# The expert stage rewritten: a transposed shared middle, the top four by eight largest, second-half gathers inside the expert loop, slot comparisons reading their numbers from PSUM

**Profiler page.** The page is one execution under the profiler, slowest core; times in us unless marked ns, Lnnn a source line. Parts: engine busy times, 40 slices in busy tenths (PEclk is TensorE's granted clock), DMA queues, the critical chain, the costliest instruction groups (busy, mean ns, idle before and its releaser), DMA issues. The chain is left out here.

```text
span 2008.4 us, 37184 instructions
## 1 busy us (share of the span) xinstructions
PE 1840.7 (92%) x12528; PEld 1644.7 (82%) x12528; DVE 1544.9 (77%) x3430; ACT 1323.3 (66%) x2678; POOL 1151.9 (57%) x842
## 2 busy tenths in 40 slices
PE   5999999999999999999999999964999999969971
PEld 4889988989899889898898899954899999965750
DVE  4788888888888888888888888877566666667815
ACT  2788887888888788888887887853455555542120
POOL 2778777877787778777777787621232323210061
PEclk8999999999999999999999999987999999989995
DMA  3687787887877878868778788640211111024075
GB/s 97 129 151 137 150 151 135 153 152 134 147 142 145 152 139 159 144 135 149 141 142 153 140 154 146 122 84 29 58 37 33 36 31 31 21 70 127 1 196 143
DMA packets 625377, 230.81 MB, mean 115 GB/s; under 512 B 576987, under 2 KB 597211, under 8 KB 625203
## 3 DMA queue, kind: packets, MB, share of 16 engines
q1 hardware_dynamic: 622131, 224.41, 56.7%
q0 software_dynamic: 3072, 4.20, 1.1%
HBM read 33.75 MB, written 10.49 MB: 22 GB/s over the span
## 5 line engine op out<-in xcount | busy, mean ns | idle before, releaser
L526 POOL TENSOR_TENSOR l_halves<-l_probs,l_halves 128x1024 f16<-128x1024 f32 (+7 forms) x384 | 603.6, 1579 | 212.6 <-ACT l_halves L702 210.4
L799 DVE TENSOR_REDUCE l_pT_lo<-l_turned 128x1024 fp32r<-128x1024 f16 (+1 forms) x320 | 349.7, 1106 | 39.0 <-PE PV L627 32.5
L714 ACT ACTIVATE l_pT_hi<-l_turned 128x1024 fp32r<-128x1024 f16 (+1 forms) x320 | 308.6, 970 | 67.6 <-PE PV L627 67.6
L702 ACT ACTIVATE l_halves<-l_probs 128x1024 f16<-128x1024 f32 (+7 forms) x384 | 307.5, 805 | 50.9 <-DMA l_turned<-l_halves 49.0
L625 PE MATMUL PV<-l_pT_hi,l_v_hi 128*128 128x256 f32 (+1 forms) x1152 | 324.1, 281 | 2.5 <-DVE l_a_lo L805 1.6
L626 PE MATMUL PV<-l_pT_lo,l_v_hi 128*128 128x256 f32 (+1 forms) x1152 | 325.8, 283 | 0.0
L627 PE MATMUL PV<-l_pT_hi,l_v_lo 128*128 128x256 f32 (+1 forms) x1152 | 324.8, 282 | 0.0
L777 DVE TENSOR_REDUCE l_part_max<-S 128x1 f32<-128x1024 f32 (+5 forms) x240 | 247.7, 1032 | 57.9 <-PE S L609 38.7
L693 ACT ACTIVATE l_probs<-S,l_neg_max 128x1024 f32<-128x1024 f32 (+5 forms) x240 | 229.8, 958 | 47.6 <-DVE l_neg_max L788 43.9
L625 PEld LDWEIGHTS PV<-l_pT_hi,l_v_hi 128*128 128x128 f32 x1152 | 221.0, 192 | 6.9 <-issue 2.1
L626 PEld LDWEIGHTS PV<-l_pT_lo,l_v_hi 128*128 128x128 f32 x1152 | 221.0, 192 | 3.3
(11 more groups left out here) (274 smaller groups left out, 5327.9 us busy)
## 6 DMA issues: line engine op xcount, KB each, us to landing
l_swapped<-l_crossed SPq DMA_DIRECT2D x256, 128.0 KB, 2.5
l_swapped<-in_wqkv SPq DMA_DIRECT2D x16, 384.0 KB, 3.3
l_turned<-l_halves SPq DMA_TRANSPOSE x384, 4.3
moe_wgu<-in_w_gu SPq DMA_DIRECT2D x16, 352.0 KB
routed<-moe_zeros SPq DMA_DIRECT2D x4, 1024.0 KB, 8.5
moe_y_routed<-routed SPq DMA_DIRECT2D x8, 512.0 KB, 7.3
l_late_hi<-l_v_hi SPq DMA_DIRECT2D x28, 128.0 KB, 2.3
l_late_lo<-l_v_lo SPq DMA_DIRECT2D x28, 128.0 KB, 2.4
```

The costliest lines, as they stand in the source:

```text
L526: pool.tensor_tensor(halves[:, n % HALVES, 0:m, 1, :], probs[:, n % 3, 0:m * P].rearrange("p (n c) -> p n c", c=P), halves[:, n % HALVES, ...
L702: act.activation(halves[:, n % HALVES, 0:m, 0, :], probs[:, n % 3, 0:m * P].rearrange("p (n c) -> p n c", c=P), ACT.Copy).then_inc(halved_ ...
L714: act.activation(pT_hi[:, CHUNKS.index((j, g)) % 2, 0:m, :], turned[:, SHARES.index((j, g // 2)) % 3, start:start + m, 0, :, :].rearrange( ...
L799: dve.tensor_reduce(pT_lo[:, CHUNKS.index((j, g)) % 2, 0:m, :], turned[:, SHARES.index((j, g // 2)) % 3, start:start + m, 1, :, :].rearran ...
```

**Starting point.**

| what | value |
|---|---|
| median of the runs | 2010.89 us |
| the profiled execution: its own time / its span | 2010.61 us / 2008.4 us |
| mean granted TensorE clock | 0.964 |
| PE / DVE / ACT / POOL busy over the span | 92% / 77% / 66% / 57% |
| 1780 to 1800 us: PE busy, clock | 10.98 of 20 us, 0.83 |
| 1800 to 1820 us: PE busy, clock | 16.03 of 20 us, 0.75 |
| 1860 to 1880 us: PE / DVE busy, clock | 20.00 / 18.32 of 20 us, 0.97 |
| 1940 to 1960 us: PE / DVE / POOL busy, clock | 16.63 / 4.58 / 13.61 of 20 us, 1.00 |
| 1980 to 2008 us: PE / DVE busy | 0.00 / 23.71 of 28 us |
| expert loop: copy of the turned gathered block (ACT), one | 382 ns |
| expert loop: wait of DVE for a free output buffer, in total | 30.4 us |
| reads of the scattered arrays, issue to landing, median | 7.3 us |
| last stores of the output, issue to landing, median | 3.2 us |

**Reference program.**

```python
# x: (2048, 256); E, K, I, IS, CAP = 16, 4, 176, 352, 128; all float32
scores = softmax(x @ gate_w.T)
topk_w, topk_i = top_k(scores, K)              # ties: the lower index first
topk_w = topk_w / (topk_w.sum(-1, keepdims=True) + 1e-20)
# rank of each (token, expert) pair among the pairs of its expert, in token order; rank >= CAP is dropped
buf[e, rank] = token; wbuf[e, rank] = weight
xg = xpad[buf]                                 # (E, CAP, 256)
mid = silu(xg @ w_gate[e]) * (xg @ w_up[e])    # (E, CAP, 176)
y.at[buf].add((mid @ w_down[e]) * wbuf[..., None])
shared = silu(x @ sw_gate) * (x @ sw_up) @ sw_down      # middle width 352
x = layernorm(x + y + shared)
```

**Modification.**

- The shared expert computes its middle already transposed: weights stationary, 512 tokens moving, in 12 units of four matmuls (spans of 128, 128 and 96 of the middle by four blocks of tokens). The transpositions and their copies are gone, and the down projection takes three matmuls a tile instead of four. Two down tiles stand ahead of the expert loop, three in its middle and eleven behind it.
- The gate's matmuls have xT stationary and write the logits tokens first.
- The top four come from the eight largest of each token (one `max` a tile), the fourth as threshold, and a scan that counts ties.
- The one-hot comparison reads its numbers 0 to 127 from PSUM, with four buffers. Tokens are found in two halves; nine one-hots are made during the shared expert, seven in the expert loop, and eight gathers are issued after the first half.
- In the expert loop each step does the up, turn and down parts first and the transposition of the next gathered block last. The loops are unrolled; rings are eight for weights and gathered blocks, four for outputs. Weights of eight experts are loaded during the norm stage; x_rows is stored from the expert stage's block.
- The final norm stage is inside the block: GpSimd adds the two scattered arrays in pairs of tiles, VectorE adds the sum to Y and makes the statistics, ScalarE normalises.

```diff
-    RING = 4
+    HOTS = 4
+    RING = 8
+    LATE = E // 2
+    EARLY = 5
+    SPANS = [(0, P), (P, P), (2 * P, INNER_S - 2 * P)]
+    UPS = [(c, j) for c in range(T // BANK) for j in range(len(SPANS))]
...
             sp.dma_start(sgu[:, :, :], sw_gu).then_inc(shared_in, 16)
...
+            for e in range(RING):
+                sp.dma_start(wgu[:, e, :, :], w_gu[e, :, :, :]).then_inc(weights_in[e], 16)
+                sp.dma_start(wdown[:, e, :, :], w_down[e, :, :, :]).then_inc(weights_in[e], 16)
...
+        numbers = S[:, 3, 0:P]
+        def shared_banks(n):
+            return (S[:, 0, :], S[:, 1, :]) if n % 2 == 0 else (TP[:, 0, :], TP[:, 1, :])
+        def shared_out(t):
+            return S[:, 2 if t < EARLY else t % 3, 0:D]
...
         def _(sp):
+            for c in range(GROUPS):
+                group = slice(PER * c, PER * (c + 1))
+                sp.dma_start(rows(x_rows)[:, group, :], Y[:, group, :]).then_inc(x_stored, 16)
...
         def _(pool):
-            pool.wait_ge(route, ROUTE["token"])
-            AHEAD = RING + 2
-            for e in range(AHEAD):
+            pool.wait_ge(route, ROUTE["token0"])
+            for e in range(LATE):
                 gather(e)
-            for e in range(E):
-                if e + AHEAD < E:
-                    gather(e + AHEAD)
+            pool.wait_ge(cleared, 16 * 2 * GROUPS)
+            for e in range(LATE - 3):
                 scatter(e)
+            pool.wait_ge(route, ROUTE["token1"])
+            ahead = LATE
+            for e in range(LATE - 3, E):
+                while ahead < E and ahead < LATE + 2 * (e - LATE + 4):
+                    gather(ahead)
+                    ahead += 1
+                scatter(e)
+            for c in range(GROUPS):
+                pool.wait_ge(y_in[c], 32)
+                for t in range(PER * c, PER * (c + 1), 2):
+                    pool.tensor_tensor(y_even[:, t:t + 2, :], y_even[:, t:t + 2, :], y_odd[:, t:t + 2, :], ALU.add).then_inc(paired, 1)
...
         def _(pe):
+            def shared_up(n):
+                c, j = UPS[n]
+                at_, wide = SPANS[j]
+                if n >= 2:
+                    pe.wait_ge(s_mixed, n - 1)
+                for half, bank in enumerate(shared_banks(n)):
                     for k in range(KT):
+                        last = pe.matmul(bank[0:wide, :], sgu[:, k, half * INNER_S + at_:half * INNER_S + at_ + wide],
+                                         xT[:, k, c * BANK:(c + 1) * BANK], start=(k == 0), stop=(k == KT - 1))
                 last.then_inc(s_up_done, 1)
+            def shared_down(t):
+                pe.wait_ge(s_mixed, len(UPS))
                 if t >= 1:
+                    pe.wait_ge(s_added, t if t < EARLY else t - 2)
+                for j, (_, wide) in enumerate(SPANS):
+                    last = pe.matmul(shared_out(t), s_mid[0:wide, j, t * P:(t + 1) * P], sdown[0:wide, j, :],
+                                     start=(j == 0), stop=(j == len(SPANS) - 1))
                 last.then_inc(s_down_done, 1)
...
+            def up(e):
+                pe.wait_ge(xgT_done, e + 1)
...
+            for t in range(TILES):
+                for k in range(KT):
+                    last = pe.matmul(PV[:, t * E:(t + 1) * E], xT[:, k, t * P:(t + 1) * P], gw[:, k, :], start=(k == 0), stop=(k == KT - 1))
...
+            INFOS = {5: (0, 1), 6: (2,), 7: (3,), 8: (4, 5), 9: (6, 7), 11: (8,)}
+            for n in range(len(UPS)):
+                shared_up(n)
+                if n == 2:
                     ranks()
+                for e in INFOS.get(n, ()):
+                    slot_info(e)
+            for t in range(2):
+                shared_down(t)
+            for s in range(E + 3):
+                for back, stage in ((1, up), (2, turn), (3, down)):
+                    if 0 <= s - back < E:
+                        stage(s - back)
+                if 1 <= s < LATE:
+                    slot_info(LATE + s)
+                if s == LATE:
+                    for t in range(2, EARLY):
+                        shared_down(t)
+                if s < E:
+                    x_turn(s)
+            for t in range(EARLY, TILES):
+                shared_down(t)
...
         def _(act):
+            act.activation(numbers, iota[:, :], ACT.Copy).then_inc(numbers_done, 1)
...
+            for s in range(E + 2):
+                for back, stage in ((1, up), (2, turn)):
+                    if 0 <= s - back < E:
+                        stage(s - back)
+                if s < E:
+                    x_turn(s)
+            for c in range(GROUPS):
...
+                act.wait_ge(offset_done, c + 1)
+                for t in range(PER * c, PER * (c + 1)):
+                    act.activation(Y[:, t, :], Y[:, t, :], ACT.Identity, bias=offset[:, t:t + 1], scale=rstd[:, t:t + 1]).then_inc(tile_ready, 1)
...
         def _(dve):
+            def one_hot(e):
+                if e >= HOTS:
+                    dve.wait_ge(info_done, e - HOTS + 1)
+                dve.tensor_tensor(onehot[:, e % HOTS, :, :], numbers.unsqueeze(1).to_broadcast([P, TILES, P]),
+                                  slot[:, :, e].unsqueeze(2).to_broadcast([P, TILES, P]), ALU.is_equal).then_inc(onehot_done, 1)
...
+            def weighted(e):
+                dve.wait_ge(down_done, e + 1)
+                if e >= 4:
+                    dve.wait_ge(added[e % 2], 16 * (e // 2 - 1))
+                dve.tensor_scalar(e_out[:, e % 4, :], TP[:, 2, 0:D], slot_gain[:, e:e + 1], None, ALU.mult).then_inc(out_done, 1)
...
+            for t in range(TILES):
+                last = dve.max(best[:, t, :], score[:, t, :])
+            routed_step("best", last)
+            shared_mid(0)
+            fourth = best[:, :, TOPK - 1:TOPK].to_broadcast(wide)
+            routed_step("above", dve.tensor_tensor(above[:, :, :], score[:, :, :], fourth, ALU.is_gt))
+            routed_step("level", dve.tensor_tensor(level[:, :, :], score[:, :, :], fourth, ALU.is_equal))
+            routed_step("wanted", dve.tensor_reduce(wanted[:, :], above[:, :, :], AX.X, ALU.add))
...
+            routed_step("chosen16", dve.tensor_copy(chosen16[:, :, :], chosen[:, :, :]))
+            shared_mid(1)
...
+            for n, more in ((3, 2), (4, 1), (5, 1), (6, 2), (7, 1), (8, 1), (9, 0), (10, 1), (11, 1)):
+                for _ in range(more):
+                    one_hot(hot)
+                    hot += 1
+                shared_mid(n)
+                if n == 9:
+                    tokens(0)
+            for t in range(2):
+                shared_add(t)
...
+                if s == LATE - 1:
+                    tokens(1)
+                if s == LATE:
+                    for t in range(2, EARLY):
+                        shared_add(t)
+            for t in range(EARLY, TILES):
+                shared_add(t)
```

More of the change, by code:

```diff
@@ L1398, in _, with expert_mix @@
             turn(HKV - 1, last=True)
-def expert_mix(nc, core, consts, gate_w, sw_gu, sw_down, w_gu, w_down, xT, x_rows, routed, meanwhile, afterwards):
-    Y, ident, S, TP, PV = core.Y, core.ident, core.S, core.TP, core.PV
+def expert_mix(nc, core, consts, gate_w, sw_gu, sw_down, w_gu, w_down, xT, x_rows, routed, out, meanwhile):
+    Y, S, TP, PV, ident = core.Y, core.S, core.TP, core.PV, core.ident
     HALF_I = INNER // 2
-    PIECES = INNER_S // HALF_I
-    RING = 4
+    INFO = 6
     NOWHERE = 4096.0
[L1410 to L1417, removed]
+    HOTS = 4
[4 more added lines that the diff above has]
+    UPS = [(c, j) for c in range(T // BANK) for j in range(len(SPANS))]
+    GROUPS, PER = 4, TILES // 4
+    EDGES = sorted({n * P for n in range(3)} | {n * HALF_I for n in range(INNER_S // HALF_I + 1)})
+    DOWN_PARTS = [(a // P, a % P, a // HALF_I, a % HALF_I, b - a) for a, b in zip(EDGES, EDGES[1:])]
     with ExitStack() as ctx:
@@ L1424, in sem @@
             return core.ctx.enter_context(nc.semaphore("moe_" + n))
[L1426 to L1429, removed]
+        iota, before, where = sb("iota", [P, P]), sb("before", [P, P]), sb("where", [P, 2, TILES])
+        before16, ones16 = sb("before16", [P, P], BF16), sb("ones16", [P, P], BF16)
+        gw = sb("gw", [P, KT, E])
+        sgu, sdown = sb("sgu", [P, KT, 2 * INNER_S]), sb("sdown", [P, len(SPANS), D])
         wgu, wdown = sb("wgu", [P, RING, KT, 2 * INNER]), sb("wdown", [HALF_I, RING, 2, D])
[L1431 to L1436, removed]
+        zeros = sb("zeros", [P, TILES // 4 * D])
+        best = sb("best", [P, TILES, 8])
+        total, total_inv, wanted, gain_sum, gain_inv = (sb(n, [P, TILES]) for n in ("total", "total_inv", "wanted", "gain_sum", "gain_inv"))
+        shifted, exps, score, above, level, count, going, chosen, gain, rest, slot = (sb(n, [P, TILES, E]) for n in (
+            "shifted", "exps", "score", "above", "level", "count", "going", "chosen", "gain", "rest", "slot"))
         chosen16, info = sb("chosen16", [P, TILES, E], BF16), sb("info", [P, TILES, E, INFO], BF16)
```

(171 more changed lines are left out.)

283 lines of the change are left out of this document (121 added, 162 removed).

**After the run.** The kernel now needs 1.6% less time.

The changed kernel takes 1977.5 us (median of four runs, 1975.8 to 1985.7) beside 2010.4 us: ratio 0.9839, 95% interval 0.9818 to 0.9860, so 33 us (28 to 37) less. The forecast was 1983 us.

What follows compares the result with a forecast made beforehand. Three successive stretches behind 1804 us with different limits, TensorE and VectorE both nearly full in the first; 33 + 3 - 6 + 2 = 32 us less, 28 kept for hand-overs, so 1983 us, range 1970 to 1997.

Steps and rivals of the forecast that it cites:

- From the gate to the first gather: 1817.8 to 1908.5 us, TensorE and VectorE both nearly full: TensorE's and VectorE's work shrinks, 90.7 us becomes about 58, 33 less.
- The shared middle's transpositions: Shared expert, ahead of the first gather: TensorE's transpositions (9.8 us) go, while up matmuls take about 47 us for 42.8.
- The idle 3.97 us ahead of the gate: Just before the gate: the wait for the x_rows store mostly goes, 3 us less.
- Reading the one-hot comparison's numbers from PSUM: VectorE's one-hots: reading from PSUM should cost the same per element; nine of 2.29 us instead of sixteen, about 21 us.
- The expert loop 6 us longer: 1908.5 to 1971.1 us: copy waits 10, searches 3.5, downs 4 enter; 5 of first gathers, about 6 of pacing go.
- The tail, 2 less: From 1971.1 us to the end: GpSimd and ScalarE take about 10 us of VectorE's work, eleven downs come first; 2 less.
- the 4 us held back for hand-overs: Whole kernel: 28 us kept of the 32 summed, for hand-overs in the unrolled stage that could not be priced.
- the 5 us of first gathers: Expert loop: gathers are early, so 5 us of first gathers was counted as leaving the loop.

**Why the forecast held, and where its terms were off.**

The kernel became 33 us faster because the stretch between the gate's logits and the transposition of the first expert's gathered tokens fell from 92.7 to 56.5 us. Its largest part is work that left the stretch: fourteen of the sixteen down tiles of the shared expert, at 1.73 us of TensorE a tile, 24 us. Putting eleven of them ahead of the experts again made the stretch 15.0 us longer, the tail behind the experts 0.5 us shorter and the kernel 12 us slower. Behind the loop they run while the last scatters end and the scattered arrays are read, as TensorE had nothing to do there before.

By TensorE's timeline the 36.2 us add up as estimates from its periods, the times from one start to the next: 24 for the downs moved, 2.6 for the transposed middle, 0.8 for two cheaper downs, 2.8 for seven slot searches moved, 5.4 for the bare wait on the first gather. That is 35.6. That it comes so near is in part luck, as this sum leaves out the waits for VectorE and the matmuls at a lower clock. These were 3.9 and 1.6 us in the stretch before and 4.2 and 2.9 after, where the first unit took 6.4 us for a usual 3.5.

The gain needed VectorE's relief too. With the old 16 x 16 comparisons back, the changed kernel's stretch is 10.2 us longer, since TensorE stands 8.7 us for the choice. With all sixteen one-hots ahead of the loop it is 8.3 longer in the one trace, though the whole time, 3 us more, is not separated from nothing. The new routing alone in the old kernel took 6.4 us off its stretch and 3 us off its time, and left TensorE full.

Point by point:

- *From the gate to the first gather 33 us less, to 58 us, as TensorE's work there shrinks.* The cause is right, the cut is not. The forecast let the first gather start behind all of TensorE's work, but the change issues it as soon as the first eight experts' tokens are found, 9.6 us before its data are used. So cut, the stretch is 44 us less (90.7 to 46.9), and the loop with its scatters 13 us longer (62.6 to 75.6) for 6 forecast. The two errors are mostly one moved boundary; cut on TensorE's events it is 36 less, to 56.5, and 7 more.
- *The shared middle's transpositions worth 9.8 us, its up matmuls 4 dearer, 6 us gained.* Mis-sized: with the middle computed and turned tile by tile again, the stretch is only 2.5 us longer. The 9.8 us was the busy time of pipelined matmuls, which overlap their neighbours. The period is 0.43 us a tile, 6.9 in all, and the up matmuls are 4.3 dearer by their periods, so 2.6 us remain.
- *The idle 3.97 us ahead of the gate, 3 less.* The gate starts 2.9 us earlier, but now takes 12.7 us instead of 10.8 with its transpositions: 64 weight loads of 128 columns for 16 moving ones. One microsecond stays. The forecast had no term for the gate. The length goes with the clock: from 1810 to 1820 us the granted clock was 0.50 here, and in two other traces of the same gate, at 0.62 and 0.63 there, it took 10.5 us.
- *Reading the one-hot comparison's numbers from PSUM costs the same.* It does, 2282 against 2287 ns.
- *The expert loop 6 us longer, as each up part waits for a copy, 10 us, and searches and downs come in.* TensorE waits 16 times 0.47 us for the copy, 7.6 us in all. By its periods the new order costs more, 0.73 us a step and 11.7 in all. But with the order put back the loop took 63.1 us for 62.1, because the second half's gathers then made TensorE wait 6.9 us, and the matmuls behind these waits ran some 4.7 us slower at a lower clock. So the term was about right as a cost, and not to be had back by the order alone. Mis-sized was what the old loop lost. Searches (2.8 us) and three downs (5.6) enter too, which with the copies is 20 us, and the loop grew by only 6.8. So some 13 us left it, of which 9.6 are waits of TensorE in the old timeline, mostly for output buffers, copies and weights; the forecast had 6.
- *The tail, 2 less.* It is 1.3 less. The first addition of routed outputs starts 14.7 us after the last expert's down, behind the eleven downs, for 13.9 before. From there to the end it is 25.5 us for 27.6. ScalarE scales and GpSimd adds, as forecast, but VectorE's additions, 418 ns each before, took up to 1483 while GpSimd added. Eight of them took 6.0 us for 2.9 without GpSimd beside them.

The sum of the terms was 32 us and the measured difference 33; the 4 us held back for hand-overs were not needed, and the time came out 5.5 us below the forecast, inside its range. The fit of the sum is luck in part. With the 5 us of first gathers counted to the stretch, the forecast has 38 less there, 11.5 more in the loop, 3 less at the gate and 2 less in the tail. Measured are 36.2, 6.8, 1.0 and 1.3: three terms together 4.5 us too good, and one 4.7 too bad.

What stays open: the sums of single undoings are not a division of the gain, as each was tried alone, and the differences below 5 us between variants rest on one trace each. No run put back the unrolled loops, the larger rings, the early weights or the final norm's place, and the 24 us for the downs are an estimate for fourteen tiles, of which eleven were moved back.

**What to carry over.**

When two engines are both near full in a stretch, look for work whose result is only needed at the end and move it to where its engine idles; price it at the period between starts, not at the busy sum of pipelined matmuls. A relief of the other engine alone shows up as that engine's idle time. And a wait taken out of a loop is worth only the distance to the next wait, here for the gathers.

**What the runs showed of the hardware.**

VectorE's additions of two SBUF tiles beside GpSimd's additions, in the changed kernel's timeline (start, duration, instruction):

```profile
1951.20 3.55 DVE L1843 TENSOR_TENSOR Y<-Y,moe_y_even 128x256 f32<-128x256 f32 x4
1958.73 2.49 DVE L1843 TENSOR_TENSOR Y<-Y,moe_y_even 128x256 f32<-128x256 f32 x4
1963.58 1.43 DVE L1843 TENSOR_TENSOR Y<-Y,moe_y_even 128x256 f32<-128x256 f32 x4
...
1957.53 2.74 POOL L1561 TENSOR_TENSOR moe_y_even<-moe_y_even,moe_y_odd 128x512 f32<-128x512 f32 x2 [0.38 <-DMA moe_y_odd<-routed]
```

Four additions take 1.43 us together once GpSimd is through (at 1960.3 us), and 2.49 and 3.55 us beside it; the longest single one took 1483 ns for 418. With the eleven downs ahead of the experts, four additions beside four of GpSimd's without a break took 5.71 us, each as long as one of GpSimd's (5.49 us for four). The Trainium skill, page "SBUF — State Buffer", section "SBUF: two separate sides", says that a VectorE operation with two SBUF inputs and a GpSimd operation that reads SBUF take a shared pair of ports as an exclusive lock: the first to start keeps it for the whole instruction, and the other "fully blocks". The trace agrees: 1483 less 418 is 1.07 us, less than one GpSimd addition of 1.3 us.

TensorE's granted clock was 0.55 of full speed from 1838 to 1848 us in the kernel with the old comparisons, where the engine had stood for 8.7 us. The shared unit right behind the wait took 4.63 us to the next one's start (1844.65 to 1849.28), against a usual 3.52. So this wait for the routing cost more than its own length.
